# Layer norm, attention and top-2 experts on one core: layout of the stored Q and K, place of the first row maxima, order of transpositions

## The edit

Four things. (1) `qk_parts` is laid out so that the 16 values of one head are 16 neighbouring rows; before, a transfer of `load_pair` had 2 groups of 8 rows, now it has one of 16. (2) The buffers of the loaded pairs (`turned`) lie over the half of `qk` that holds K, which is free once all parts are stored; POOL loads pairs 0 and 1 there as soon as that is so, instead of ACT and SP after the last block. (3) The 64 maxima products of the first half, the turning of their maxima and the 20 first products of the second half move beside expert blocks 26 to 36, eight to a block, in bank 7, one at a time; blocks 25 to 37 are written out instead of looped. The first scores come right behind the last `up`, ahead of the last `down`. (4) In the QK stage a quarter of the products of the chunk before follows each transposition. The wait for `s_rope` ahead of the experts becomes one for `s_qkr` after the first block's transposition.

```diff
+EARLY = 26
+EARLY_ROW = MAXMM + 8
+def early_use(t, j):
+    i = 2 * UNITS * (t - EARLY) + j
+    if i < 0 or i > MAXMM + 4 * LEAD:
+        return None, 0, 0
+    if i == EARLY_ROW:
+        return "R", 0, 0
+    return ("M", 0, i) if i < MAXMM else ("M", 1, i - MAXMM - (i > EARLY_ROW))
...
-    parts = nc.dram_tensor("qk_parts", [2, 4, P, TOK], F32, kind="Internal").ap()
-    qk = sb("qk", [P, 4, TOK])
+    parts = nc.dram_tensor("qk_parts", [2, 2, NH * HD, TOK], F32, kind="Internal").ap()
+    with nc.sbuf_tensor("qk", [P, 4, TOK], F32) as qk:
+        pass
+    sb("output_rows", [P, 2 * TOK])
+    turned = sb("turned", [P, 4, S], F32R)
...
+    def rows_of_parts(part, n, t0):
+        return parts[part, n // 2].rearrange("(p e) t -> e p t", e=2)[n % 2][:, t0:t0 + TC]
+
-    def load_pair(eng, m, p, roles):
-        for role in roles:
+    def load_pair(eng, m, p, done):
+        for role in range(2):
             dst = (qT, kT)[role][p].bitcast(F32)
             for r in range(B):
                 for j, part in enumerate(((0, 0, 1), (0, 1, 0))[role]):
                     row = r * HR + j * HD
-                    eng.dma_start(dst[row:row + HD, :],
-                                  parts[part, 2 * role:2 * role + 2, ds(m * (HD // 2), HD // 2), r * S:(r + 1) * S]
-                                  ).then_inc(s_kq, 16)
+                    eng.dma_start(dst[row:row + HD, :], parts[part, role, ds(m * HD, HD), r * S:(r + 1) * S]
+                                  ).then_inc(done, 16)
...
@@ gpsimd: after the 32 splits
-        pool.wait_ge(s_lo, 4 * NC)
-        pool.wait_ge(s_dn, NBLK - 1)
-        ones_rows(0, 0)
+        for i in range(2):
+            pool.wait_ge(s_his[i], 16 * 2 * NC)
+        pool.wait_ge(s_los, 16 * 4 * NC)
+        for p in range(2):
+            ones_rows(p, 2 * p)
+            load_pair(pool, p, p, s_kq0)
+            pool.wait_ge(s_kq0, 16 * LOADS * (p + 1))
+        pool.wait_ge(s_up, UNITS * (NBLK - 1))
...
@@ scalar
-            if k % 8 == 1 and k > 8:
+            if k % 8 == 4 and k > 8:
                 rope_table(k // 8)
...
-        act.wait_ge(s_yo, NBLK)
-        for i in range(2):
-            act.wait_ge(s_his[i], 16 * 2 * NC)
-        act.wait_ge(s_los, 16 * 4 * NC)
-        load_pair(act, 0, 0, (0,))
...
@@ tensor: QK stage (products(c, j) makes quarter j)
-            if j == 0 and c > 0:
-                products(c - 1)
-                if c % 2 == 0:
+            if c > 0:
+                products(c - 1, j)
+                if j == 3 and c % 2 == 0:
                     rope_table(c // 2)
-        products(NC - 1)
+        for j in range(4):
+            products(NC - 1, j)
...
-        pe.wait_ge(s_rope, 2 * NC)
...
+        def beside(t, j):
+            kind, n, e = early_use(t, j)
+            if kind == "M":
+                if n > 0 and e == EARLY_ROW - MAXMM:
+                    pe.wait_ge(s_rc, 1)
+                elif n + e > 0:
+                    pe.wait_ge(s_mr, MAXMM * n + e)
+                max_product(n, 0, e, bank[7])
+            elif kind == "R":
+                pe.wait_ge(s_mr, EARLY_ROW)
+                turn_rows(0, bank[7])
...
@@ tensor: up(t, p), after each group of gate or up products
                     ins.then_inc(done, 1)
+                    if isinstance(t, int):
+                        beside(t, 2 * u + 1 - j)
...
         turn_block(0, 0)
+        pe.wait_ge(s_qkr, 2 * NC)
         for t in range(3):
             expert_block(t, t % 2)
-        with pe.Fori(1, (NBLK - 3) // 2) as i:
+        with pe.Fori(1, EARLY // 2 - 1) as i:
             for p in range(2):
                 expert_block(2 * i + 1 + p, 1 - p)
-        expert_block(NBLK - 2, 1)
+        pe.wait_ge(s_kq0, 16 * LOADS)
+        for t in range(EARLY - 1, NBLK - 1):
+            expert_block(t, t % 2)
         down(NBLK - 2, 1)
         up(NBLK - 1, 0)
-        down(NBLK - 1, 0)
-        pe.wait_ge(s_yo, NBLK)
-        pe.wait_ge(s_idb, 1)
...
-        pe.wait_ge(s_kq, 16 * LOADS)
-        for e in range(MAXMM):
-            if e >= 3:
-                pe.wait_ge(s_mr, e - 2)
-            max_product(0, 0, e, bank[RING[e % 3]])
-        pe.wait_ge(s_mr, MAXMM)
-        places = ring_places()
-        for e in range(4 * LEAD):
...
+        pe.wait_ge(s_hT, NBLK)
         for s in range(2):
+            pe.wait_ge(s_hc, UNITS * NBLK - 1 + s)
             scores(0, 0, 0, 0, s)
+        down(NBLK - 1, 0)
+        pe.wait_ge(s_x2, UNITS * NBLK)
+        pe.wait_ge(s_yr, NBLK)
         pair(0, 0, first=True)
...
@@ vector: expert_block(t, p)
             gate(t, p, 0)
+            if isinstance(t, int):
+                beside(t, 0)
             if ahead:
                 params(t + 1, 1 - p)
+            if isinstance(t, int):
+                beside(t, 1)
             for u in range(1, UNITS):
                 gate(t, p, u)
+                if isinstance(t, int):
+                    beside(t, 2 * u)
                 hidden(t, p, u - 1)
+                if isinstance(t, int):
+                    beside(t, 2 * u + 1)
```

More of the change, by code:

```diff
@@ L162, in program @@
     keep = sb("keep", [P, 2, NT])
[L163 to L166, removed]
+    r3 = sb("r3", [P, 8400])
     mean, var, rstd, rstd2, t0, t1, t2 = (small[:, i, :] for i in range(7))
@@ L208, in program @@
             pexp[i][j], n = cut(r2, n, HALF)
+    rden, _ = cut(r2, n, 4, 4)
+    n = up1.shape[1] * H + HC * D + 2 * (2 * BH * D + BH)
     mx, n = cut(r2, n, B, HT, 4)
     mneg, n = cut(r2, n, B, HT)
-    rden, n = cut(r2, n, 4, 4)
-    mparts, n = cut(tail, 0, B, 2, HT)
-    mrow, n = cut(tail, n, P)
+    mparts, n = cut(r2, n, B, 2, HT)
+    mrow, n = cut(r2, n, P)
     qT = [turned[:, i, :] for i in range(2)]
@@ L293, in program @@
     s_rtm, s_rtc, s_hi, s_lo = sem("rope_table_turned"), sem("rope_table_copied"), sem("high_part"), sem("low_part")
-    s_his, s_los, s_kq = [sem(f"high_stored{i}") for i in range(2)], sem("low_stored"), sem("pair_loaded")
+    s_his, s_los = [sem(f"high_stored{i}") for i in range(2)], sem("low_stored")
+    s_kq0, s_kq = sem("first_pairs_loaded"), sem("pair_loaded")
     s_zb, s_gb, s_wu, s_wd, s_ys = ([sem(f"{nm}{i}") for i in range(2)] for nm in (
@@ L439, in _ @@
         turn(NBLK - 2, 1, ahead=False)
-        turn(NBLK - 1, 0, ahead=False)
-        sp.wait_ge(s_yo, NBLK)
-        store(NBLK - 1, 0)
         def rows_of(half, p, r, j):
@@ L460, in pair_rows @@
         def pair_rows(m, p):
[L461 to L464, removed]
+            if not isinstance(m, int) or m > 0:
+                max_rows(2 * m, 0, p)
+            if not isinstance(m, int) or 0 < m < NPAIR - 1:
                 sp.wait_ge(s_pv, STEPS * m)
-                load_pair(sp, m + 1, 1 - p, (0, 1))
+                load_pair(sp, m + 1, 1 - p, s_kq)
             max_rows(2 * m + 1, 1, p)
@@ L470, in _ @@
         xt = x.rearrange("(c t p) d -> c p t d", t=8, p=P)
-        sp.wait_ge(s_dn, NBLK - 1)
-        sp.wait_ge(s_ones, 2)
-        for i in range(2):
[L474 to L477, removed]
+        max_rows(0, 0, 0)
+        turn(NBLK - 1, 0, ahead=False)
+        sp.wait_ge(s_yo, NBLK)
+        store(NBLK - 1, 0)
         pair_rows(0, 0)
@@ L536, in split @@
             pool.wait_ge(s_hi, k + 1)
-            pool.dma_start(parts[0, n, :, t0:t0 + TC], high[k % 2]).then_inc(s_his[k % 2], 16)
+            pool.dma_start(rows_of_parts(0, n, t0), high[k % 2]).then_inc(s_his[k % 2], 16)
             nc.gpsimd.tensor_tensor(x0.bitcast(F32R), x0, high[k % 2], ALU.subtract).then_inc(s_lo, 1)
             pool.wait_ge(s_lo, k + 1)
-            pool.dma_start(parts[1, n, :, t0:t0 + TC], x0).then_inc(s_los, 16)
+            pool.dma_start(rows_of_parts(1, n, t0), x0).then_inc(s_los, 16)
         pool.wait_ge(s_hT, 1)
@@ L586, in _ @@
         pool.wait_ge(s_vb, B)
-        pool.wait_ge(s_yo, NBLK)
-        ones_rows(1, 2)
         stage(1, 1)
@@ L756, in pair @@
                         copy_out(n - 1)
-        act.wait_ge(s_yo, NBLK)
-        for i in range(2):
-            act.wait_ge(s_his[i], 16 * 2 * NC)
-        act.wait_ge(s_los, 16 * 4 * NC)
-        load_pair(act, 0, 0, (0,))
-        for p in range(2):
-            act.wait_ge(s_ys[p], 16 * ((NBLK + 1 - p) // 2))
         for m in range(NPAIR):
@@ L856, in _, with products @@
         pe.wait_ge(s_vc, NT)
[L858 to L868, removed]
+        def products(c, j):
+            if j == 0:
+                pe.wait_ge(s_yT, 4 * (c + 1))
+            u = 5 * (c // 2) + 1 + 2 * (c % 2) + j // 2
+            if j % 2 == 0 and u >= 3:
+                qk_freed(u - 3)
+            if u == 2:
+                pe.wait_ge(s_pos, 1)
+            for h in range(DC):
+                ins = mm(bank[QK_BANKS[u % 3][j % 2]], wqk[:, h, j, :], ynT[c % 2][:, h, :],
+                         start=(h == 0), stop=(h == DC - 1))
+            if j % 2 == 1:
                 ins.then_inc(s_qkm, 1)
@@ L897, in turn_block, with max_product, turn_rows @@
             ins.then_inc(s_btr, 1)
```

(57 more changed lines are left out.)

## The program it belongs to

```python
qkv = einsum('bsd,ed->bse', xn, w_qkv)            # 16 heads of 16
q, k = rope(q), rope(k)
attn = softmax(q @ k.T) @ v                       # no scale, 2048 keys
attention = attn @ w_out.T
xf = layernorm(xn) * g + b ; logits = xf @ router_w      # 8 experts, top 2
expert(x) = clip(clip(x1 * silu(x2)) @ Wo + bo)   # x1 = ln(x) @ W1 + b1, x2 = clip(ln(x) @ W2 + b2)
```

## The kernel as it stood

| what | before |
|---|---|
| time, median of 3 | 2682.85 us (2677.39 to 2687.36) |
| profiled execution, its own time / its span | 2693.1 / 2691.3 us |
| mean granted PE clock of the span | 0.933 |
| busy share PE / DVE / ACT / POOL | 92% / 73% / 46% / 11% |
| chain that ended last | PE 66%, DMA 15%, DVE 11%, SP's queue 4% |
| of it, by line | `DMA turned<-qk_parts` 15%, `SPq L357` 4% |
| 560 to 600 us (experts), busy of 40 us | PE 40.0, DVE 21.7, ACT 6.0; clock 1.00 |
| 1450 to 2600 us (attention), busy of 1150 us | PE 1060, DVE 974, ACT 747; clock 0.93 |

### Its profile

The page is one execution under the profiler, slowest core; times in us unless marked ns, Lnnn a source line. Parts: engine busy times, 40 slices in busy tenths (PEclk is TensorE's granted clock), DMA queues, the critical chain, the costliest instruction groups (busy, mean ns, idle before and its releaser), DMA issues.

```text
span 2691.3 us, 37422 instructions
## 1 busy us (share of the span) xinstructions
PE 2477.1 (92%) x13046; PEld 1412.8 (52%) x13046; DVE 1970.6 (73%) x3834; ACT 1229.2 (46%) x1507; POOL 287.6 (11%) x314
## 2 busy tenths in 40 slices
PE   6788999999999994999999999999999889889999
PEld 5547888888888883433333333333333333333335
DVE  6666755555555552898988888898889788788874
ACT  2521111111111110176766666676667566566674
POOL 1267700000000001000000000000000230330000
PEclk7899999999999997598988989899899899899999
DMA  6138855455455441000000000000200220220001
GB/s 249 36 133 299 311 174 180 164 174 185 168 174 173 164 159 51 16 9 25 20 6 25 24 5 21 24 14 12 87 25 10 47 54 6 52 52 5 24 1 63
DMA packets 133850, 230.27 MB, mean 86 GB/s; under 512 B 19776, under 2 KB 102624, under 8 KB 130528
## 3 DMA queue, kind: packets, MB, share of 16 engines
q1 hardware_dynamic: 113828, 192.87, 20.6%
q0 software_dynamic: 17408, 33.60, 4.7%
q10 hardware_dynamic: 2492, 2.19, 0.3%
HBM read 178.22 MB, written 49.88 MB: 85 GB/s over the span
## 4 chain that ended last, share of the span: by engine, by line
PE 66%; DMA 15%; DVE 11%; SPq 4%; issue 2%; ACT 1%; DVEq 0%; ACTq 0%
PE sc L911 15%; DMA turned<-qk_parts 15%; PE bank L998 14%; PE bank L972 13%; PE bank L922 10%; DVE r L1356 9%; PE bank L911 5%; SPq L357 4%; PE sc L983 2%; PE bank L868 1%; PE sc L823 1%; PE sc L868 1%; PE sc L896 1%; PE sc L1048 1%; DMA r<-in_L_attn_x_dram 1%
## 5 line engine op out<-in xcount | busy, mean ns | idle before, releaser
L1356 DVE TENSOR_REDUCE r<-bank 128x1 f32<-128x512 f32 x2048 | 1276.4, 683 | 251.5 <-PE bank L972 248.1
L747 ACT ACTIVATE r<-sc 128x1024 f32<-128x1024 f32 x1024 | 992.3, 1021 | 521.6 <-PE sc L983 519.7
L972 PE MATMUL bank<-turned 48*128 48x512 f32 x2048 | 776.1, 505 | 142.4 <-DMA turned<-qk_parts 102.2
L972 PEld LDWEIGHTS bank<-turned 48*128 48x128 f32 x2048 | 315.4, 196 | 861.4 <-DVE r L1356 655.0
L998 PE MATMUL bank<-r 128*17 128x512 f32 x4096 | 571.5, 631 | 0.1
L983 PE MATMUL sc<-turned 50*128 50x512 f32 x2048 | 482.1, 421 | 2.5 <-ACT r L747 2.5
L911 PE MATMUL sc<-r 128*128 128x256 f32 x1872 | 426.3, 381 | 3.1 <-ACT r L713 3.1
L724 ACT ACTIVATE r<-r 128x512 f32<-128x512 f32 x156 | 98.3, 630 | 677.0 <-DVE r L1293 677.0
L911 PEld LDWEIGHTS sc<-r 128*128 128x128 f32 x1872 | 357.1, 191 | 53.4 <-ACT r L713 3.7
L983 PEld LDWEIGHTS sc<-turned 50*128 50x128 f32 x2048 | 292.3, 197 | 25.6 <-ACT r L747 12.1
L922 PE MATMUL bank<-r 128*128 128x256 f32 x1248 | 275.8, 379 | 2.2 <-DVE r L1307 2.2
(11 more groups left out here) (161 smaller groups left out, 1181.6 us busy)
## 6 DMA issues: line engine op xcount, KB each, us to landing
r<-in_L_ffn_W_dram SPq DMA_DIRECT2D x78, 1024.0 KB, 6.8
r<-in_L_ffn_Wo_dram SPq DMA_DIRECT2D x39, 1024.0 KB, 5.7
turned<-qk_parts SPq DMA_DIRECT2D x186, 128.0 KB
slot_rows<-qk SPq DMA_DIRECT2D x13, 771.0 KB, 16.8
r<-slot_rows SPq DMA_DIRECT2D x39, 256.0 KB, 5.7
slot_out<-r SPq DMA_DIRECT2D x39, 256.0 KB, 2.2
qk_parts<-r POOLq DMA_DIRECT2D x32, 256.0 KB, 5.5
qk_parts<-qk POOLq DMA_DIRECT2D x32, 256.0 KB, 5.2
```

The costliest lines, as they stand in the source:

```text
L747: nc.scalar.activation(pexp[kt % 2][s], sc[s], ACT.Exp).then_inc(s_exp, 1)
L972: mm(dst, qT[p][r * HR:r * HR + SROWS, q0:q0 + P], kT[p][r * HR:r * HR + SROWS, k * 512:(k + 1) * 512], start=True, stop=True).then_inc(s_ ...
L1356: V.tensor_reduce(mx[:, r, t, k:k + 1], bank[held], AX_X, ALU.max).then_inc(s_mr, 1)
```

## On the chip

| | before | after |
|---|---|---|
| time, median | 2685.11 us | 2522.81 us |
| ratio, 95% interval | | 0.94, 0.9379 to 0.9421 |
| span of the profiled execution | 2691.3 us | 2521.5 us |
| mean granted PE clock of the span | 0.933 | 0.991 |

"Busy" counts a unit's instructions. The granted clock is a share of PE's full clock: in the traces of this case it is 0.50 or 1.00, and figures between are means over a window.

What follows compares the result with a forecast made beforehand. PE was taken to set the pace in attention, with DVE close behind. The terms -67 - 64 - 80 + 42 - 5 - 3 gave -177, about 2506 us, stated as 2500 us, range 2455 to 2560.

Steps and rivals of the forecast that it cites:

- That two row groups mean two engines: In attention's loads: two row groups keep about 2 engines of 16 busy (0.11); one group of 16 rows spreads over all.
- That a stop costs more than itself: In attention: clock 0.50 for 12 to 14 us after each wait, about 4.6 us lost, 14 times: -64 us.
- the waits (67): In attention: PE's 14 waits for the next pair's load go, because the load ends before its first use: -67 us.
- The passage from experts to attention: Between last down product and first scores: the 92.7 us go, except down product, a wait, scores and reader: -80 us.
- the better clock of the first pair: At the start of attention: pair 0 starts at a better clock, -5 us.
- The products beside the expert blocks: In the expert blocks: 85 products and a transposition at 0.39 us add PE time, +38 to 45 us.
- The waits for the single bank: Beside the expert blocks: some moved products wait shortly for their one bank, included in the +38 to 45 us.
- The front: Ahead of the experts: PE's wait of 5.4 us for the rotation goes in part, -3 us.
- The way to slower: Beside the blocks every product waits for DVE's read, clock 0.50; transfers stay on two engines: about 2780 us; slower: 0.03.

## Afterwards

### Why the prediction was right, and which terms were mis-sized

**The main cause.** Each of the loads that SP sends within attention ran on two of 16 DMA engines (a share of 0.12 in ten of them; in the other four, with the gathers beside them, 0.52 to 0.55 for both together) and ended after PE's first use of it. PE stopped 14 times, 67.4 us in all, and behind each stop its granted clock was 0.50, for some 3 to 17 us. Four long stops, in the pairs where POOL's gathers ran beside the load, made 43.2 of the 67.4 us. With the 16 rows of a transfer in one group instead of two groups of 8, a load's DMA share is 0.95 instead of 0.12, PE waits for no load, the clock is 1.00, and the interval from pair to pair falls from 97.2 us on average to 88.5. That is 112.4 us over 13 intervals. The layout alone, put into the kernel before, took 2551 us against 2688: 137 of the change's 162 us, some 18 of them from a shorter wait for the first pair's load (16.9 instead of 34.7 us).

**That two row groups mean two engines** was read from a DMA share of 0.11 and stated with an "as if". It holds: with the old layout and transfers of 8 rows the share was 0.49 and the time 2560 us. Shares of 0.12, 0.49 and 0.95 for groups of 2, 8 and 16 are 1.9, 7.8 and 15.2 of 16 engines, and 2, 8 and 16 packets under 512 B went with a transfer.

**That a stop costs more than itself** was put at 4.6 us of lost clock behind each wait, 64 us in all. That the clock falls behind a stop holds: with a stop of 2.1 us in each pair but the last and no load behind it, put back into the changed kernel, the clock fell to 0.50 and a pair took 94.1 instead of 88.5 us on average. The size was too large. The pairs and the end gained 112.4 + 6.4 = 119 us where the two terms, the waits (67) and the clock behind them (64), had 131; so the clock part was about 51 us, 3.7 a stop, near the 3.5 of the run with the stop. The step that failed is the assumption that the clock stays down for 12 to 14 us after every wait, which fits the first pairs of attention: beside their stops the first three intervals before the change lost 4.5 to 4.7 us against the 88.5 of after. But four stops lasted 10.7 to 11.1 us, the clock fell while PE still stood, and these intervals lost only 3.2 us beside the stop; and behind two stops the clock was down for only some 3 us, which lost 0.9.

**The passage from experts to attention** was put at -80 us, and the better clock of the first pair at -5. They were -85.6 and -8.1. The -80 kept two items too many: a wait of 2.2 us, which lies ahead of the 92.7 us from the last down product to the scores, and the scores' 1.6 us, which now stand where that wait was.

**The products beside the expert blocks** were put at 38 to 45 us, 85 products and a transposition at 0.39 us each and some waits for their bank. They are 84 and a transposition, and they cost 52.7 us, 0.62 each. The failed step is the unit price: 0.39 us was the duration of a product in the attention stream, where its neighbours overlap it (PE makes an instruction every 0.16 us there, 148 in 24 us); between two groups of `up` products its weight load stands free, with 0.33 us idle ahead of it and 0.24 behind. The waits for the single bank, which were expected, are not seen to add: the gap was 0.33 us also where DVE's read had ended before. Whether products in twos would be cheaper was not tried.

**The move of the first maxima** is thus worth less than its 80 us: against the kernel with the new layout alone, the passage and the first pair still shrink by 73 us (200.6 to 127.8 us from the last block's transposition to the first load that SP sends in its loop over the pairs), and 52.7 come back in the blocks, 20 net.

**The front** was put at -3 us, a part of the 5.4 us for which PE waited for the rotation. It is -7.5, counted from the start of the QK stage. The stage takes 18 us less (72.1 instead of 90.2), but PE then waits 16 us for the first block's slot rows. What is left is the whole wait for the rotation and some 2 us by which POOL's last scatter of slot rows ends earlier (83.7 instead of 85.4 us after the stage began). The reordering alone gave 2678 us against 2688. The other 2.5 us of the -10 lie ahead of the stage, where nothing was changed; the stage's start moved by 5 us between kernels that are equal there (104.9 to 110.3 us).

**The way to slower**, with PE waiting for every read beside the blocks and the clock at 0.50 there, did not happen: the clock was 1.00 in the blocks, and PE's products stood 0.4 us in all for reads.

The forecast, 2500 us, lay 23 us below the measured 2523. Of these, 7 are the terms: their sum was 177 us, and the profile gained 169.8. The over-sized clock and the under-sized products, some 24 us together, were set against a larger gain at the passage, the first pair and the front, 16 us, so that the sum came out near by errors that cancel. Another 6 are the rounding of 2506 to 2500. The last 10 are the base: the terms were read in an execution of 2693.1 us and taken from a median of 2682.85.

### What to carry to other kernels

Where a load's DMA share is low, look at how the rows of a transfer are grouped: here two groups of 8 rows in DRAM gave a share of 0.12, though the 16 rows were one group at the other end. One group of 16 rows (0.95) moved the same bytes in 11 us instead of 31, and twice as many transfers of 8 rows (0.49) in 20 us, which was soon enough too. A wait of 2 us that recurs once a round on a saturated PE can be worth more than its length in the list of waits (here 2.1 us of stop cost 5.6 us a round on average): compare the granted clock and the instructions per microsecond right behind it with those of an undisturbed stretch. When work is moved into a saturated stage, price it by what it adds to the stage's period there (here 0.62 us a product), not by its duration in a stage where its neighbours overlap it (0.39 us).

### What had not been expected

- A stop of about 1.06 us, the same in every pair but the last and put into the changed kernel with no load behind it, brought the clock down in 8 of 13 intervals and left it at 1.00 in 5 (91.8 to 92.1 us against 89.2); what decides between them was not looked into.
- Sending got cheaper too: the median `dma_start` of a load took 625 ns on SP with two row groups, 316 ns with one of 16 rows and 277 ns with one of 8. A load is sent in about 6 us with 16 rows to a transfer instead of 9.5; in 24 transfers of 8 rows it takes 10.
- Four times as many engines did not move the load four times as fast: 2, 8 and 16 engines moved 49, 77 and 134 GB/s. What limits the larger numbers was not looked into.
